# Column quarters for the values' products of the middle attention

## The edit

In the middle attention a unit's four heads write to the four quarters of the PSUM partitions (`32 * h`) instead of one (`32 * g`). The four units of a tile add up in one bank, which is held from the first to the last of them, and ScalarE copies it out once per tile, all 128 partitions. The order of the 128 features becomes head-in-unit first, unit second: the values are placed accordingly, the null values, `wo` and the softmax sums are put in that order (`wo` and the null values through a copy in DRAM at the start).

```diff
-    misc_full=(31, 19), ...
+    misc_full=(31, 11), ...
-    pT_full=(8, 8), ..., yraw_ready=(8, 8), sink_shift=(2, 2),
+    pT_full=(8, 8), ..., yraw_ready=(8, 2), y_full=(0, 2), sink_shift=(2, 2),
...
+            result=(0.3, 16.5),        # in HOLD_US
...
             if frame.unit(lag + 1):
                 k, s = frame.unit(lag + 1)
-                frame.weigh = n
-                self.side.append(self.bank_for("weigh", ("yraw_ready", UNITS * k + s + 1)))
-                n += 1
+                if ffn:
+                    frame.weigh = n
+                    self.side.append(self.bank_for("weigh", ("yraw_ready", UNITS * k + s + 1)))
+                    n += 1
+                elif s % 4 == 0:
+                    self.result[k, s // 4] = self.bank_for("result", ("yraw_ready", 4 * k + s // 4 + 1))
...
-        LOADS = 15, 12, 3
+        LOADS = 15, 11, 5
...
+        def by_head(cols):
+            return cols.rearrange("p (g h) -> p g h", g=G)
+        def rows_by_head(L, cols):
+            return by_head(cols) if L.ffn else cols.rearrange("p (h g) -> p g h", g=G)
...
-            load(null_v[:, :], rows[0:1, R_VN:R_VN + P].rearrange("o (p c) -> (o p) c", c=1), loaded_second)
+            for h in range(4):
+                sp.dma_start(by_half.rearrange("(h g d) n -> h g d n", h=4, g=G)[h],
+                             mid_w[:, M_O:M_END].rearrange("(g h d) n -> h g d n", g=G, h=4)[h]).then_inc(permuted, 16)
+                sp.dma_start(null_by_half.rearrange("(h g d) n -> h g d n", h=4, g=G)[h],
+                             rows[0, R_VN:R_VN + P].rearrange("(g h d n) -> h g d n", g=G, h=4, n=1)[h]).then_inc(permuted, 16)
...
-            load(wm[:, :], mid_w, loaded_third)
+            load(wm[:, 0:M_O], mid_w[:, 0:M_O], loaded_third)
+            sp.wait_ge(permuted, 128)
+            load(wm[:, M_O:M_END], by_half, loaded_third)
+            load(null_v[:, :], null_by_half, loaded_third)
...
-                            for h in range(4):
-                                last = pe.matmul(y[32 * g:32 * g + 32, 0:P], vz[:, j, c, 4 * g + h, :],
-                                                 pT[:, s % 2, c, h * P:(h + 1) * P],
-                                                 start=(c == 0 and h == 0), stop=(c == lt % 2 and h == 3))
-                    last.then_inc(S["misc_full"], 1)
+                    bank, owner = L.result[k, lt]
+                    y = ps[:, BANK_SIDE + bank, :]
+                    if g == 0 and owner:
+                        pe.wait_ge(*S.at(*owner))
+                    for c in range(keys(lt) // P):
+                        for h in range(4):
+                            last = pe.matmul(y[32 * h:32 * h + 32, 0:P], vz[:, j, c, 4 * g + h, :],
+                                             pT[:, s % 2, c, h * P:(h + 1) * P],
+                                             start=(g == 0 and c == 0), stop=(g == 3 and c == lt % 2))
+                    if g == 3:
+                        last.then_inc(S["y_full"], 1)
...
-                            for h in range(4):
-                                last = dve.tensor_copy(to[:, :, h, h, :], misc[:, 0:P]
-                                                       .rearrange("p (g h d) -> p g h d", g=G, h=4)[:, :, h, :])
+                            for g in range(G):
+                                last = dve.tensor_copy(to[:, g, :, g, :], misc[:, 0:P]
+                                                       .rearrange("p (g h d) -> p g h d", g=G, h=4)[:, g, :, :])
...
-                    dve.tensor_tensor(denom[:, lt % 2, :], total[:, lt % 2, :], sexp[:, lt % 2, :], ALU.add)\
+                    dve.tensor_tensor(by_head(denom[:, lt % 2, :]), by_head(total[:, lt % 2, :]),
+                                      rows_by_head(L, sexp[:, lt % 2, :]), ALU.add)\
...
-                    dve.reciprocal(rinv[:, lt % 2, :], denom[:, lt % 2, :]).then_inc(S["rinv_ready"], 1)
+                    dve.reciprocal(rows_by_head(L, rinv[:, lt % 2, :]), by_head(denom[:, lt % 2, :])).then_inc(S["rinv_ready"], 1)
...
-                    act.activation(sexp[:, lt % 2, :], sshift[:, lt % 2, :], ACT.Exp).then_inc(S["sink_exp"], 1)
+                    act.activation(rows_by_head(L, sexp[:, lt % 2, :]), by_head(sshift[:, lt % 2, :]), ACT.Exp).then_inc(S["sink_exp"], 1)
...
-                        to, come = yraw[32 * g:32 * g + 32, lt % 2, 0:P], y[32 * g:32 * g + 32, 0:P]
-                    act.activation(to, come, ACT.Copy).then_inc(S["yraw_ready"], 1)
...
+                    elif g == 3:
+                        act.activation(yraw[:, lt % 2, 0:P], ps[:, BANK_SIDE + L.result[k, lt][0], 0:P], ACT.Copy)\
+                            .then_inc(S["yraw_ready"], 1)
```

More of the change, by code:

```diff
@@ L149 @@
     stats=(2, 2), moments=(2, 2), pow_ready=(2, 1), rstd=(1, 1), xn_ready=(2, 0), normed=(2, 2), xT_ready=(1, 1),
-    misc_full=(31, 19), rot_ready=(20, 4), q_ready=(8, 1), kT_ready=(0, 1), k_ready=(2, 4),
+    misc_full=(31, 11), rot_ready=(20, 4), q_ready=(8, 1), kT_ready=(0, 1), k_ready=(2, 4),
     v_ready=(2, 2), null_ready=(0, 2), scores_full=(8, 8), rowmax=(8, 8), shift_ready=(8, 8), exp_done=(8, 8),
-    pT_full=(8, 8), pT_ready=(8, 8), pT1_ready=(4, 4), yraw_ready=(8, 8), sink_shift=(2, 2),
+    pT_full=(8, 8), pT_ready=(8, 8), pT1_ready=(4, 4), yraw_ready=(8, 2), y_full=(0, 2), sink_shift=(2, 2),
     sink_exp=(2, 2), denom=(2, 2), rinv_ready=(2, 2), null_step=(0, 4), rT_ready=(2, 2), rT_stored0=(16, 16), rT_stored1=(16, 16),
@@ L170 @@
 FRAME_US, SCORES_US = 5.2, 1.2
-HOLD_US = dict(turn_x=(0.6, 1.0), rope=(1.6, 1.5), value=(0.6, 2.5), null=(0.4, 0.8), weigh=(1.0, 1.0),
+HOLD_US = dict(turn_x=(0.6, 1.0), rope=(1.6, 1.5), value=(0.6, 2.5), null=(0.4, 0.8), weigh=(1.0, 1.0), result=(0.3, 16.5),
                turn_p0=(0.65, 1.5), turn_p1=(0.65, 4.0), turn_r=(0.4, 2.5), project=(2.0, 1.0), turn_h=(0.4, 2.0),
@@ L239, in __init__ @@
         self.side = [self.bank_for(kind, self.freed_by(0, 0, kind, arg)) for kind, arg in self.front]
-        self.turned = {}
+        self.turned, self.result = {}, {}
         n = len(self.front)
@@ L307, in build @@
     routed = nc.dram_tensor("routed", (XROWS, D), F32).ap()
+    by_half = nc.dram_tensor("by_half", (P, D), F32).ap()
+    null_by_half = nc.dram_tensor("null_by_half", (P, 1), F32).ap()
     answers = nc.dram_tensor("answers", (NBLOCKS * P, D), F32).ap()
@@ L434, in build @@
         cleared = sem("cleared")
+        permuted = sem("permuted")
         pads_zero = sem("pads_zero")
@@ L788, in turn_probs, with weigh @@
                     last.then_inc(S["pT_full"], 1)
-                def weigh(k, s, y, use):
-                    side_free(use)
+                def weigh(k, s, use):
                     b, j, lt, g = 2 * k + s // 8, s // 8, s // 4, s % 4
@@ L797, in weigh @@
                     pe.wait_ge(*S.at("v_ready", 2 * b + 1 + lt % 2))
-                    for c in range(keys(lt) // P):
-                        if L.ffn:
+                    if L.ffn:
+                        y = side_of(L, use)
+                        side_free(use)
+                        for c in range(keys(lt) // P):
                             for side in range(2):
@@ L804, in weigh @@
                                                  start=(c == 0), stop=(c == lt % 2))
-                        else:
-                            for h in range(4):
-                                last = pe.matmul(y[32 * g:32 * g + 32, 0:P], vz[:, j, c, 4 * g + h, :],
-                                                 pT[:, s % 2, c, h * P:(h + 1) * P],
-                                                 start=(c == 0 and h == 0), stop=(c == lt % 2 and h == 3))
-                    last.then_inc(S["misc_full"], 1)
+                        last.then_inc(S["misc_full"], 1)
+                        return
+                    bank, owner = L.result[k, lt]
+                    y = ps[:, BANK_SIDE + bank, :]
+                    if g == 0 and owner:
+                        pe.wait_ge(*S.at(*owner))
+                    for c in range(keys(lt) // P):
+                        for h in range(4):
[4 more added lines that the diff above has]
+                        last.then_inc(S["y_full"], 1)
                 first_front(L, front_step)
@@ L824, in body @@
                             use = frame.weigh
-                            weigh(k, s, side_of(L, use), use)
+                            weigh(k, s, use)
                         if frame.unit(L.lag):
@@ L1017, in front_step @@
                         if later(b):
-                            dve.wait_ge(*S.at("yraw_ready", 8 * (b - 1)))
+                            dve.wait_ge(*S.at("yraw_ready", (8 if L.ffn else 2) * (b - 1)))
                         if L.ffn:
@@ L1317, in copy_pT1, with copy_y @@
                     act.activation(pT[:, s % 2, 1, :], ps[:, BANK_SIDE + L.turned[k, s][1][0], :], ACT.Copy).then_inc(S["pT1_ready"], 1)
-                def copy_y(k, s, y, use):
+                def copy_y(k, s, use):
```

(20 more changed lines are left out.)

## The computation

```python
# x: (8, 256, 128); 16 heads, 4 + 4 features per head in queries and keys, 8 in values
qs, ks = heads(x @ wq_sem), heads(x @ wk_sem)
qg, kg = rope(heads(x @ wq_geo)), rope(heads(x @ wk_geo))
v = heads(x @ wv)                          # (b, 16, 256, 8)
# one learned null key and value stands ahead of the 256 keys
scores = qs @ ks_full.T / sqrt(4) + qg @ kg_full.T / sqrt(4)
probs = softmax(where(causal_with_null, scores, -1e9))
out = probs @ v_full                       # the values' products
return out.transpose(...).reshape(b, t, 128) @ wo

x = x + 0.5 * ffn(layernorm(x))            # attention (16 heads of 64) + 32 experts, top 4
x = x + attn(layernorm(x))                 # the middle attention
x = x + 0.5 * ffn(layernorm(x))
```

## Baseline

| | |
|---|---|
| median of 3 runs | 1495.81 us (1491.95 to 3492.77) |
| profiled execution, its own time | 1497.21 us |
| its span in the profile | 1495.3 us |
| TensorE (PE) busy | 1121.1 us, 75% |
| its weight loads (PEld) | 819.9 us, 55% |
| VectorE (DVE) | 846.3 us, 57% |
| GpSimd (POOL) | 735.5 us, 49% |
| ScalarE (ACT) | 583.6 us, 39% |

### Profiler output for the unedited kernel

The page is one execution under the profiler, slowest core; times in us unless marked ns, Lnnn a source line. Parts: engine busy times, 40 slices in busy tenths (PEclk is TensorE's granted clock), DMA queues, the critical chain, the costliest instruction groups (busy, mean ns, idle before and its releaser), DMA issues.

```text
span 1495.3 us, 24198 instructions
## 1 busy us (share of the span) xinstructions
PE 1121.1 (75%) x7194; PEld 819.9 (55%) x7194; DVE 846.3 (57%) x2165; ACT 583.6 (39%) x2252; POOL 735.5 (49%) x988
## 2 busy tenths in 40 slices
PE   3999988887149846999999959988888882498400
PEld 2666666665137734777767646665565652377300
DVE  3878888874114324666666447778878851134212
ACT  0555455444014422555555506554444440144100
POOL 1235666655654225556554122455665656542375
PEclk9999999997569976999999979999999985599755
DMA  5677866664124310111111001221320111243222
GB/s 146 147 175 164 192 168 139 140 138 114 41 64 131 103 57 23 29 29 29 31 30 22 19 7 26 73 83 48 83 55 24 42 43 43 58 129 104 73 63 54
DMA packets 110956, 117.42 MB, mean 79 GB/s; under 512 B 16368, under 2 KB 96368, under 8 KB 110832
## 3 DMA queue, kind: packets, MB, share of 16 engines
q1 hardware_dynamic: 86608, 57.91, 14.5%
q10 hardware_dynamic: 12960, 34.87, 11.2%
q0 software_dynamic: 11264, 23.09, 5.5%
HBM read 57.82 MB, written 58.00 MB: 77 GB/s over the span
## 4 chain that ended last, share of the span: by engine, by line
PE 38%; issue 12%; POOL 12%; DVE 6%; POOLq 2%; another core or an unknown queue 2%; DMA 1%; ACT 1%; ACTq 0%; DVEq 0%
PE ps L807 6%; PE ps L768 5%; PE ps L870 5%; PE ps L786 5%; PE ps L889 4%; POOL shared L1627 3%; PE ps L682 3%; POOLq L456 2%; POOL qT L1442 2%; PE ps L741 2%; PE ps L881 2%; PE ps L708 2%; POOL routed L1533 1%; PE ps L802 1%
## 5 line engine op out<-in xcount | busy, mean ns | idle before, releaser
L1306 ACT ACTIVATE prob<-ps,shift 128x128 f32<-128x128 f32 (+1 forms) x768 | 311.9, 420 | 160.3 <-DVE shift L1045 154.3
L1042 DVE TENSOR_REDUCE top<-ps 128x4 f32<-128x512 f32 (+1 forms) x192 | 183.1, 953 | 67.1 <-PE ps L741 24.8
L1442 POOL TENSOR_TENSOR qT<-rot_a,rot_b 128x256 f32<-128x256 f32 x128 | 93.0, 727 | 217.4 <-DVE rot_b L1002 216.5
L1050 DVE COPY pT<-ps 128x512 f32<-128x512 f32 x192 | 132.1, 688 | 98.2 <-PE ps L786 94.7
L1328 ACT ACTIVATE yraw<-ps 128x256 f32<-128x256 f32 (+1 forms) x192 | 66.2, 345 | 311.1 <-PE ps L802 219.4
L682 PE MATMUL ps<-xT,wf 128*128 128x256 f32 x640 | 169.9, 397 | 10.5 <-DVE pT L1050 5.1
L786 PE MATMUL ps<-tb,prob 128*128 128x128 f32 x1152 | 171.0, 285 | 5.9 <-ACT prob L1306 4.2
L786 PEld LDWEIGHTS ps<-tb,prob 128*128 128x128 f32 x1152 | 124.8, 142 | 68.7 <-issue 61.5
L1306 ACT ACTIVATION_READ_ACCUMULATOR prob<-ps,shift 128x1 f32 x768 | 157.6, 205 | 0.0
L1533 POOL DMA_INDIRECT routed<-row_out,row_at x128 | 130.8, 1022 | 25.0 <-issue 23.7
L1617 POOL DMA_INDIRECT qT<-routed,rows_at x96 | 91.6, 954 | 102.4 <-PE ps L860 53.8
(11 more groups left out here) (153 smaller groups left out, 1924.9 us busy)
## 6 DMA issues: line engine op xcount, KB each, us to landing
routed<-nothing ACTq DMA_DIRECT2D x16, 2048.0 KB, 12.3
spread<-turned SPq DMA_DIRECT2D x64, 256.0 KB
answers<-yraw SPq DMA_DIRECT2D x48, 256.0 KB
shared<-in_w_up SPq DMA_DIRECT2D x32, 256.0 KB
qT<-routed SPq DMA_DIRECT2D x96, 64.0 KB
shared<-in_w_down SPq DMA_DIRECT2D x32, 128.0 KB
routed<-row_out,row_at POOLq DMA_INDIRECT x128
turned_both<-rT SPq DMA_DIRECT2D x16, 128.0 KB
```

Of the source, the lines that this page charges most:

```text
L1042: dve.tensor_reduce(top1[:, s % 2, :], score_view(L, s, lt), AX.X, ALU.max, negate=True)\
L1050: dve.tensor_copy(pT[:, s % 2, 0, :], ps[:, BANK_SIDE + L.turned[k, s][0][0], :]).then_inc(S["pT_ready"], 1)
L1306: last = act.activation(prob[:, s % 4, h, 0:keys(lt)], score_view(L, s, lt)[:, h, :], ACT.Exp, bias=shift[:, lt % 2, one:one + 1], accum_o ...
L1442: pool.tensor_tensor(qT[:, par, block_of(L, i), :], rot_a[:, i % 2, :], rot_b[:, i % 2, :], ALU.add)\
```

## Expected

TensorE was taken to set the pace in the middle attention, busy 39.5 of 40 us. Of 63 us saved there a third was taken off: 1496 - 42 = 1454 us, 8 times in 10 between 1435 and 1482.

## On the chip

The kernel now needs 3.3% less time.

| | median | ratio to the kernel before (95% interval) |
|---|---|---|
| before | 1495.47 us | |
| after | 1443.99 us (1441.74 to 1446.82) | 0.9666 (0.9652 to 0.968) |

The change makes the kernel 51.5 us faster by the medians, 3.3% by the ratio. The ratio is of fast runs alone, the medians are of all runs.

The account below looks back on a forecast made before the run.

Parts of the forecast that it names:

- How many run at once: Middle attention, products of the values: four column quarters overlap, 0.027 us a record instead of 0.109, saving 63 us over 64 units.
- ScalarE's copies: Middle attention: the 48 copies of 0.27 us saved on ScalarE lie off the path.
- What does not arrive: Middle attention: a third of the 63 us is lost as waits on VectorE's copies, banks and row transfers begin to show.
- Banks and row transfers: Middle attention: waits on banks and row transfers begin to show, within the third taken off the 63 us.
- the strongest way to the other side: Result bank held over four units, three banks left: each of 64 units waits 1 us, eating the whole gain, 1500 us.
- The start: Start of the kernel: some more small transfers, perhaps 2 us.

## Review

### Why the prediction was right

The main cause of the 51.5 us is TensorE: products of the values that ran one after the other in one column quarter run four at a time in four quarters. In the profile their busy time falls from 96.4 to 34.5 us, while TensorE was what set the pace there (39.5 of 40 us busy). Two runs show it from both sides. With the heads put back in one quarter, and the shared bank and the single copy kept, the kernel took 1495.24 us, ratio 1.0002 (0.9984 to 1.002). With the four quarters put alone into the kernel before (its copy then leaves three of a unit's four heads out of the result), it took 1452.97 us, ratio 0.97 (0.9664 to 0.9735).

The steps of the prediction, which gave 1454 us with a range of 1435 to 1482:

- **How many run at once.** The size was taken from the other attention, where products in two column halves streamed twice the columns in the same time; so four quarters were put at a quarter of the time per record, 0.027 us instead of 0.109, and 63 us of TensorE in all. The trace shows 0.0275 us and 61.9 us. This agrees with the Trainium skill, page "TensorEngine Tiling (Array Packing)", section "Theoretical Speedup", which allows up to fourfold where a dimension is 32 or less; here that is the 32 columns of weights.
- **ScalarE's copies.** They were called off the path. That held: saving 48 copies, with the quarters undone, gained nothing (1495.24 us).
- **What does not arrive.** A third, 21 us, was taken off for waits that begin to show once TensorE is faster. Of TensorE's 61.9 us the middle attention got 45.9 us shorter, so 16 us were lost, a quarter. The term was too large by 5 us, which is half of why the forecast lay 10 us above the measured time. The place was right: VectorE's copies of the transposed probabilities first, banks second. The steady stretch of the middle attention, from its first products of the values until its scores end, shows it (columns: us, then TensorE's busy time and records, its loads, VectorE, ScalarE, GpSimd, clock, DMA); first before, then the changed kernel:

```profile
589.20:855.00 265.80, 262.54 (x1630) 186.82 (x1630) 164.24 (x432) 141.72 (x612) 131.23 (x137) 0.99 0.12 27
...
588.60:811.50 222.90, 205.15 (x1622) 128.69 (x1622) 168.94 (x431) 130.05 (x562) 130.38 (x136) 0.99 0.15 32
```

  TensorE's idle time rose from 3.3 us (265.80 - 262.54) to 17.8 us (222.90 - 205.15): 13.2 us ahead of products, 3.6 us ahead of the turned sums (the transposes of the softmax sums' reciprocals).
- **What makes the copies late.** VectorE is 76% busy there (168.9 of 222.9 us), but the mean hides the reason. The lines of VectorE in the changed kernel before one of TensorE's waits of 1.7 us show a burst:

```profile
704.29 2.10 DVE L1157 SCALAR_TENSOR_TENSOR xr<-answer,wtop,xr 128x128 f32<-128x128 f32 x8
706.53 0.49 DVE L978 BATCH_NORM_STATS2 stat<-xr 128x6 f32<-128x128 f32 x2
707.05 0.29 DVE L1112 TENSOR_TENSOR xr<-ps,xr 128x128 f32<-128x128 f32 x1
707.26 0.68 DVE L1071 TENSOR_REDUCE top<-ps 128x4 f32<-128x512 f32 x1
...
708.41 0.68 DVE L1079 COPY pT<-ps 128x512 f32<-128x512 f32 x1
```

  The transposes for that copy were done at about 705.7 us; the copy came at 708.4, behind eight updates of the residual (2.1 us), the next sequence's statistics and a row maximum, and the next products started at 709.14 after 1.69 us of idle TensorE. Before, the same burst stood ahead of the same copy, and TensorE's products waited 0.44 us behind it, 2.6 us in six times. Without those updates for seven of the eight sequences the kernel took 1430.4 us, 13.6 us less than the changed one, and the products' wait for copies in the steady stretch went from 13.2 to 3.0 us: just the six waits of 1.7 us are gone, though VectorE's busy share is almost the same (156.2 of 212.9 us, 73%). The Trainium skill, page "TensorEngine Tiling (Array Packing)", warns in "PSUM Bottleneck" that the copies out of PSUM may become the limit after a fourfold speedup of TensorE; the trace agrees in the place of the new wait, but the run says that the work ahead of the copies made most of it.
- **Banks and row transfers.** They were named as waits too. TensorE's waits ahead of the turned sums, which take a bank that such a copy frees, are new with the shared bank (first before, then the changed kernel, whole program):

```profile
L700 PE MATMUL ps<-tb,rinv 128*16 128x128 f32 x96 | 19.0, 280 | 0.0
...
L721 PE MATMUL ps<-tb,rinv 128*16 128x128 f32 x96 | 19.0, 280 | 4.1 <-DVE pT L1079 3.6 <-issue 0.4
```

  In all four profiles with the shared bank they are 3.4 to 3.6 us behind such copies, and in the two with a bank per unit 0.4 us at most. With the shared bank and one quarter the middle attention took 317.8 us, 4.1 us more than before. With the quarters this cost does not show in the sum: with a bank per unit and the quarters alone the middle attention took 269.0 us, and TensorE waited 18.0 us ahead of products in the steady stretch; with the shared bank it took 267.8 us. So the strongest way to the other side, that a bank held over four units costs 1 us per unit and eats the whole gain, did not happen. The wait for the normalised rows is 0.2 us up to 820 us.
- **The start.** The small transfers were to cost 2 us, which the forecast's sum (1496 - 42) did not carry. This step failed: the first transposes start at 20.3 to 21.7 us in the four profiles with these transfers and at 22.6 and 22.9 us in the two without, so the start became a little earlier. Why was not tried.

About 6 us of the difference of the medians (51.5 against 45.7 of the spans) lie outside what the two profiles compare, as the profiled execution of the changed kernel was slower than its median; they are not explained.

### What to carry to other kernels

Where the weights of a matmul fill only 32 columns, look at which PSUM partitions a set of matmuls writes to: here products for one quarter followed each other, products for four quarters shared the time of one, and that was worth 62 us of TensorE's busy time by changing one index. A good size for it may be had from another place in the same trace that already does it. Before counting the gain as time, look for the engine next in line and at what stands ahead of its short, needed copies in program order: a burst of 2 us that had cost TensorE 0.44 us cost it 1.7 us here.

### What was not expected of the hardware

The order of the products in the program did not matter. When a head's two blocks came one after the other, so that neighbours in the program share a quarter, sixteen records took 0.67 us and the kernel 1445.59 us, against 0.64 us and 1443.99 us. Had a product for a busy quarter held up those behind it, I would have expected 1.0 us or more for sixteen, an estimate from the 0.109 us of a record in one quarter. The trace names no quarter for a record, so how the four streams are kept apart is not shown, nor whether the compiled program keeps the order written; the Trainium skill says, in "TensorEngine Tiling (Array Packing)", "Key Properties", that tiles execute loads of weights and matmuls independently, and the run is in line with that.

The loads of weights overlap each other too: sixteen of them, 109 ns each, are done in 0.38 us in the unit at 701.60 us, while its matmuls run. Before, sixteen took 1.67 us, about one after the other. The first row is the unit of before, the second the changed one's (us, then matmuls and loads with their busy time):

```profile
749.44 1.67 PEld L807 LDWEIGHTS ps<-pT,shared 128*32 128x32 f32 x16 [0.53 <-issue]
...
701.59:702.24 0.65, 0.64 (x16) 0.38 (x16) 1.00 0.00 0
```

In both kernels the loads run while matmuls do (before, 1.67 us of loads beside 1.93 us of matmuls), and all of them use all 128 rows. That differs from a sentence of the Trainium skill, page "TensorE: Matmul & The Clock Gate", part 3, "The mechanism", by which a load overlaps running matmuls only if it goes to other row groups, though the same section also lets a load into a background buffer of weights go ahead; the measurement decides.
